# Six layers over 96 tiles: the four MLP groups of a layer moved from behind its sixteen attention tiles into the periods of the stream, and v's projection into the time of the exponentials

**Profile.** One profiled execution on the slowest core, in us unless ns is written; L12 is line 12 of the kernel. 1 busy time (PEld: TensorE's weight loads), 2 busy tenths in 40 slices (PEclk: granted clock), 3 DMA queues, 4 the chain that ended last, 5 costly groups with the idle time before them and its releaser, 6 DMA issues. The chain is left out here.

```text
span 3940.4 us, 106843 instructions
## 1 busy us (share of the span) xinstructions
PE 2811.7 (71%) x40482; PEld 1837.8 (47%) x40483; DVE 3024.3 (77%) x5520; ACT 2885.5 (73%) x5591; POOL 790.9 (20%) x502
## 2 busy tenths in 40 slices
PE   5366665556655665688878887887788778877887
PEld 2144444444444444455545553555355545544554
DVE  5998989999899889677757766776677667757774
ACT  4999999999999999467646764676477657755764
POOL 0000000000000000143323322342334233423331
PEclk7565656666666666699989998998899999999998
DMA  0000000000000000122212221222122122212221
GB/s 24 3 7 7 8 7 8 8 7 7 7 7 7 7 7 4 49 54 58 60 45 48 58 65 33 55 57 63 39 54 56 54 50 54 57 48 53 56 54 62
DMA packets 92776, 138.95 MB, mean 35 GB/s; under 512 B 32672, under 2 KB 34976, under 8 KB 91168
## 3 DMA queue, kind: packets, MB, share of 16 engines
q1 hardware_dynamic: 92448, 134.54, 14.4%
HBM read 23.27 MB, written 1.05 MB: 6 GB/s over the span
## 5 line engine op out<-in xcount | busy, mean ns | idle before, releaser
L423 ACT ACTIVATE junk_act<-scores,points 128x1024 bf16<-128x1024 f32 x512 | 581.1, 1139 | 21.1 <-DVE points L500 21.1
L371 PE MATMUL ps<-q_stack,k_stack 72*128 72x128 bf16 x2048 | 402.7, 285 | 179.1 <-ACT exps_t_a L438 175.9
L358 PE MATMUL ps<-k_stack,q_stack 72*128 72x512 bf16 x512 | 226.3, 559 | 418.8 <-DMA k_stack<-k_parts 224.6
L1174 PE MATMUL ps<-w_qkv,x_tile 128*128 128x512 f32 x768 | 401.0, 649 | 143.1 <-DVEq L1532 71.4
L1394 ACT ACTIVATE exps_b<-ps,less_max,rnorm_q_scaled 128x64 f32<-128x64 f32 x1536 | 464.1, 440 | 27.3 <-DVE less_max L1548 24.1
L1128 POOL TENSOR_TENSOR k_cos<-k_normed,rotary_scaled 128x1024 f32<-128x1024 f32 x96 | 225.8, 2352 | 1153.3 <-DVE k_normed L1517 890.0
L373 PE MATMUL ps<-minus_ident,drops 128*128 128x128 bf16 x2048 | 405.9, 286 | 0.0
L371 PEld LDWEIGHTS ps<-q_stack,k_stack 72*128 72x128 bf16 x2048 | 271.4, 134 | 254.7 <-issue 239.7
L1544 DVE TENSOR_REDUCE max_b<-ps 128x16 f32<-128x1024 f32 x96 | 117.6, 1225 | 328.0 <-PE ps L1214 328.0
L438 ACT ACTIVATE exps_t_a<-ps 128x512 f32<-128x512 f32 x512 | 281.7, 589 | 94.6 <-PE ps L373 94.5
L1372 ACT ACTIVATE squares<-ps 128x1024 f32<-128x1024 f32 x192 | 196.5, 1024 | 190.4 <-PE ps L1174 163.9
(11 more groups left out here) (207 smaller groups left out, 6470.0 us busy)
## 6 DMA issues: line engine op xcount, KB each, us to landing
v_windows<-v_tok SPq DMA_DIRECT2D x1536, 64.0 KB
w_qkv<-b_wqkv SPq DMA_DIRECT2D x7, 1536.0 KB, 6.7
q_stack<-q_parts SPq DMA_DIRECT2D x288, 16.0 KB
k_stack<-k_parts SPq DMA_DIRECT2D x288, 16.0 KB
w_o<-b_wo SPq DMA_DIRECT2D x7, 512.0 KB, 3.5
w<-b_w SPq DMA_DIRECT2D x7, 341.0 KB, 3.1
w<-b_w SPq DMA_DIRECT2D x7, 192.0 KB, 3.0
x<-x_t SPq DMA_DIRECT2D x1, 1024.0 KB, 5.0
```

The costliest lines, as they stand in the source:

```text
L358: mm = nc.tensor.matmul(ps[:, BANK * (2 * (j % 2) + h):BANK * (2 * (j % 2) + h + 1)], qs[:, n % SLOTS, P * j:P * (j + 1)], ks[:, n % SLOTS ...
L371: nc.tensor.matmul(out, ks[:, n % SLOTS, P * c:P * (c + 1)], qs[:, n % SLOTS, P * j:P * (j + 1)], start=True, stop=False)
L423: nc.scalar.activation(junk_a[:, j % 2, :], S[:, g, j, :], ACT.Sign, bias=at, accum_out=cnt[:, g, k, j:j + 1]).then_inc(s_ct, 1)
L1174: mm = nc.tensor.matmul(ps[:, BANK * i:BANK * (i + 1)], xst[:, p1, :], w_qkv[:, BANK * i:BANK * (i + 1)], start=True, stop=True)
```

**Old kernel.**

| | before |
|---|---|
| measured time, median of 3 | 3947.71 us |
| profiled execution: its time, its span | 3942.18 us, 3940.4 us |
| PE busy | 2811.7 us (71%) |
| DVE busy | 3024.3 us (77%) |
| ACT busy | 2885.5 us (73%) |
| POOL busy | 790.9 us (20%) |
| mean granted TensorE clock | 0.805 |

**Computes.**

```python
def attn_layer(x, Wqkv, qs, ksc, Wo):            # 16 heads of 64
    q, k, v = jnp.split(x @ Wqkv, 3, -1)
    q = rotary(l2norm(q) * qs); k = rotary(l2norm(k) * ksc)
    out = local_attention(q, k, v)               # windows of 32, each sees itself and the one before
    return out @ Wo
def ffn_layer(x, g, bln, W1, b1, W2, b2):        # 128 -> 2 x 341 -> 128
    xn = (x - mu) / jnp.sqrt(var + 1e-05) * g + bln
    a, gate = jnp.split(xn @ W1 + b1, 2, -1)
    return a * jax.nn.gelu(gate, approximate=False) @ W2 + b2
for i in range(6):
    x = attn_layer(shift_tokens(x), ...) + x
    x = ffn_layer(shift_tokens(x), ...) + x
```

**Patch.** The six layers become one stream of 96 periods. The four MLP groups are spread over the periods: in a group's four periods TensorE takes in turn its down projection, its mean, its variance and the spread of its reciprocal deviation (with the gate and up projections of chunks 0 and 1 behind, and chunk 2 at the start of the next period). These use one bank of the ring ("side"), which must be read before the probabilities are turned. A tile of the next layer waits only for its own group. The variance is now one column per token, its reciprocal root comes from the same Newton steps as the norms of q and k, and a diagonal matrix spreads it. In each period v's projection moves up, before q's, and ScalarE empties it between two halves of the exponentials; the output projection moves behind both. VectorE begins a period with the products of q's rotation, ahead of the maxima, and takes the row sums before it normalises k. The weights of q, k and v load apart, and rotary tables are rescaled by eighths. The periods are unrolled sixteenfold, with a loop over layers 1 to 4. Lines taken out are mostly left out below, since the functions above show them.

```diff
         ring = lambda i: ps[:, BANK * (4 + i % 2):BANK * (5 + i % 2)]
+        side = ring(1)
...
-        for n_ in range(TILES + 1):
-            in_period = ((CT_, n_ - 1), (PT_, n_), (TQ_, n_ + 1), (TK_, n_ + 1), (V_, n_ + 2))
-            USES += [(what, t) for what, t in in_period if 0 <= t < TILES]
+        for n_ in range(ALL + 1):
+            in_period = ((CT_, n_ - 1), (V_, n_ + 2), (PT_, n_), (TQ_, n_ + 1), (TK_, n_ + 1))
+            USES += [(what, n) for what, n in in_period if 0 <= n < ALL]
...
+        def layers(eng, prologue, period):
+            prologue()
+            for t in range(TILES):
+                period(0, t)
+            with eng.Fori(1, DEPTH - 1) as l:
+                for t in range(TILES):
+                    period(l, t)
+            for t in range(TILES + DRAIN):
+                period(DEPTH - 1, t)
...
+                def mean(m):
+                    pe.wait_ge(s_x, 2 * m + 2)
+                    nc.tensor.matmul(side, M["mean_w"][:], xs[:], start=True, stop=True).then_inc(s_mean, 1)
+                def variance(m):
+                    pe.wait_ge(s_xq, m + 1)
+                    for c in range(4):
+                        mm = nc.tensor.matmul(side[:, 16 * c:16 * (c + 1)], xq[:, P * c:P * (c + 1)], M["mean_w"][:, 0:16],
+                                              start=True, stop=True)
+                    mm.then_inc(s_var, 1)
+                def rstd_by_token(m):
+                    pe.wait_ge(s_dg, m + 1)
+                    nc.tensor.matmul(side, M["mean_w"][:], dg[:].rearrange("p c k -> p (c k)"),
+                                     start=True, stop=True).then_inc(s_bc, 1)
+                def gate_up(m, c):
+                    o, n_ = CH[c]
+                    if c:
+                        pe.wait_ge(s_ge, 3 * m + c)
+                    nc.tensor.matmul(ring(0)[0:n_, :], w1[:, DI + o:DI + o + n_], xl[:], start=True, stop=True).then_inc(s_g, 1)
+                    if c:
+                        pe.wait_ge(s_h, 3 * m + c)
+                    nc.tensor.matmul(ring(1)[0:n_, :], w1[:, o:o + n_], xl[:], start=True, stop=True).then_inc(s_a, 1)
+                def down(m):
+                    pe.wait_ge(s_h, 3 * m + 3)
+                    for c, (o, n_) in enumerate(CH):
+                        mm = nc.tensor.matmul(side, w2[0:n_, c, :], hid[0:n_, c, :], start=(c == 0), stop=(c == 2))
+                    mm.then_inc(s_o, 1)
...
+                def period(l, t):
+                    n, j = TILES * l + t, t % 4
+                    m = group(l, t, 1 if j else 2)
+                    if within(l, t):
+                        scores(l, t)
+                    if j == 0 and m is not None:
+                        gate_up(m, 2)
+                    if within(l, t - 1):
+                        if j == 0 and m is not None:
+                            pe.wait_ge(s_ge, 3 * m + 3)
+                            pe.wait_ge(s_h, 3 * m + 3)
                         turn_ctx(l, t - 1)
+                    if within(l, t + 2):
+                        project_v(l, t + 2)
+                    if within(l, t + 3):
+                        project(l, t + 3, 0)
+                    if m is not None:
+                        if within(l, t + 2):
+                            pe.wait_ge(s_c, emptied(V_, l, t + 2, 1))
+                            pe.sem_inc(M["passed"], 1)
+                        elif within(l, t - 1):
+                            pe.wait_ge(s_c, emptied(CT_, l, t - 1, 1))
+                            pe.sem_inc(M["passed"], 1)
+                        (down, mean, variance, rstd_by_token)[j](m)
+                    if within(l, t - 1):
                         project_out(l, t - 1)
+                    side_free = (((s_fo, G), (s_xc, 0), (s_ve, 0), (s_rd, 0))[j])
+                    if within(l, t):
+                        if within(l, t - 1):
+                            pe.wait_ge(s_yo, n + 1)
+                        if m is not None:
+                            pe.wait_ge(side_free[0], m + 1 + side_free[1])
+                            pe.sem_inc(M["passed"], 1)
+                        turn_probs(l, t)
+                        probs_v(l, t)
+                    if within(l, t + 1):
+                        turn_q(l, t + 1)
                         turn_k(l, t + 1)
+                    gates = j == 3 and m is not None
+                    if within(l, t + 3):
+                        project(l, t + 3, 1)
+                    if gates:
+                        pe.wait_ge(s_xn, m + 1)
+                        if within(l, t + 1):
+                            pe.wait_ge(s_c, emptied(TK_, l, t + 1, 1))
+                        elif within(l, t):
+                            pe.wait_ge(s_c, emptied(PT_, l, t, 1))
+                        pe.sem_inc(M["passed"], 1)
+                        gate_up(m, 0)
+                        gate_up(m, 1)
...
+                    n, at = TILES * l + t, (t % QT) * P
+                    act.wait_ge(s_fo, G * (l + t // TILES) + t % TILES // 4 + 1)
+                    act.sem_inc(M["passed"], 1)
                     act.wait_ge(s_v, 2 * n + 2)
...
+                def exps(l, t, half):
+                    if half == 0:
+                        act.wait_ge(s_sub, TILES * l + t + 1)
+                        act.sem_inc(M["passed"], 1)
+                    for h in range(BH // 2 * half, BH // 2 * (half + 1)):
                         at = BANK * (6 + h % 2) + 2 * WIN * (h // 2)
                         ins = nc.scalar.activation(pe_[:, h, :], ps[:, at:at + 2 * WIN], ACT.Exp, bias=less[:, h:h + 1],
+                                                   scale=rq[:, t % 2, h:h + 1])
                         if h % (BH // 2) == BH // 2 - 1:
                             ins.then_inc(s_e, 1)
...
+                def gelu(m, c):
+                    o, n_ = CH[c]
+                    act.wait_ge(s_g, 3 * m + c + 1)
+                    nc.scalar.activation(gel[0:n_, c, :], ring(0)[0:n_, :], ACT.Gelu,
+                                         bias=b1[0:n_, 3 + c:4 + c]).then_inc(s_ge, 1)
...
+                def period(l, t):
+                    j = t % 4
+                    m = group(l, t, 1 if j else 2)
+                    if within(l, t + 2):
                         squares(l, t + 2, 1)
+                    if within(l, t + 1):
+                        halo(l, t + 1)
+                    if within(l, t + 3):
+                        stage(l, t + 3)
+                    if j == 0 and m is not None:
+                        gelu(m, 2)
+                    if within(l, t - 1):
+                        turned_out(CT_, l, t - 1, lambda c: ct[:, c, :])
+                    if within(l, t):
+                        exps(l, t, 0)
+                    if within(l, t + 2):
+                        v_out(l, t + 2)
+                    if within(l, t):
+                        exps(l, t, 1)
+                        turned_out(PT_, l, t, lambda c: pt[:, c, :])
+                    if within(l, t + 3):
                         squares(l, t + 3, 0)
+                    if within(l, t + 1):
+                        qk_out(l, t + 1)
+                    if j == 0 and group(l, t, 1) is not None:
+                        shifted(l, t, group(l, t, 1))
+                    if j == 1 and m is not None:
+                        squared(m)
+                    if j == 3 and m is not None:
+                        gelu(m, 0)
+                        gelu(m, 1)
...
+                def centred(m):
+                    dve.wait_ge(s_mean, m + 1)
+                    V.tensor_tensor(xc[:], xs[:], side, ALU.subtract).then_inc(s_xc, 1)
+                def variance_out(m):
+                    dve.wait_ge(s_var, m + 1)
+                    V.tensor_scalar(ss[:, 2 * BH:], side[:, 0:64].rearrange("p (c r) -> p c r", r=16)[:, :, 0], EPS, None,
+                                    ALU.add).then_inc(s_ve, 1)
+                def diagonal(m):
+                    V.tensor_tensor(dg[:], M["ident"][:].unsqueeze(1).to_broadcast([P, 4, P]),
+                                    yr[:, 2 * BH:].unsqueeze(2).to_broadcast([P, 4, P]), ALU.mult).then_inc(s_dg, 1)
+                def normed(m):
+                    dve.wait_ge(s_bc, m + 1)
+                    V.scalar_tensor_tensor(out=xc[:], in0=side, scalar=float(P), in1=xc[:],
+                                           op0=ALU.mult, op1=ALU.mult).then_inc(s_rd, 1)
+                def hidden(m, c):
+                    o, n_ = CH[c]
+                    dve.wait_ge(s_a, 3 * m + c + 1)
+                    dve.wait_ge(s_ge, 3 * m + c + 1)
+                    V.scalar_tensor_tensor(out=hid[0:n_, c, :], in0=ring(1)[0:n_, :], scalar=b1[0:n_, c:c + 1],
+                                           in1=gel[0:n_, c, :], op0=ALU.add, op1=ALU.mult).then_inc(s_h, 1)
+                def mlp_added(t, m):
+                    b, at = group_at(t, 2)
+                    dve.wait_ge(s_o, m + 1)
```

(221 more changed lines are left out.)

490 lines of the change are left out of this document (175 added, 315 removed).

**Estimate beforehand.** Engines coupled in a ring, VectorE's chain about 16.0 us, TensorE becoming a co-limit. Layers of 342 against 378.64 us save about 218 us; less 45 us for fill and drain, about 173 us: 3775 us, range 3670 to 3870.

**Outcome.** The edit cost 3.7% of the run time.

| | before | after |
|---|---|---|
| measured time, median of 4 runs | 3944.91 us | 4088.62 us (4080.33 to 4099.52) |
| ratio, 95% interval | | 1.0366 [1.0332, 1.0400] |
| profiled execution: its time, its span | 3942.18 us, 3940.4 us | 4099.52 us, 4097.3 us |
| PE, DVE, ACT busy | 2811.7, 3024.3, 2885.5 us | 2864.1, 2968.7, 2862.4 us |
| mean granted TensorE clock | 0.805 | 0.797 |

The last two lines are worked out from the starts of the mask matmuls, one pair to a period. In the new kernel such a period also carries a quarter of an MLP group, so the mean of all sixteen periods, 403.6 / 16 = 25.2 us, is what the forecast's 21.4 us has to be held against.

A forecast was written before the change was run, and what follows sets the result against it.

The forecast's parts named there:

- the forecast's 21.4 us: Average period forecast for the changed kernel, over four periods with the MLP in them; it makes 342 us per layer.
- The boundary between layers: MLP phase with the stream's emptying and filling around it, about 78 us per layer; removed five times, its work put into periods.
- plain period: Attention period without the MLP crossings, put at 18.5 to 19 us in the new order, against 18.76 us before.
- The small operation that scales q's norms: VectorE's scaling of 16 columns, 1.46 us before, should be shorter right behind k's norm.
- the fill and the drain of the stream: One filling and one emptying of the whole stream, about 45 us to be paid back from about 218 us saved.
- two crossings of 5 us: Gate, gelu, hidden and up crossing between engines, with a 1.28 us activation table load each way: some 5 us each.
- the 12 us of TensorE's work on the MLP: Per group, in four periods: gate, up and down 9.2 us, mean, variance and spread some 3 us more.
- the filled gap: VectorE's 2.73 us of idle time, filled with q's products; part returns as a wait for the later output projection.
- The way to the other side: In-order queues serialise gate, gelu and hidden in crossing periods: average 24 us, whole about 4010 us; slower given 0.07.

**Why the prediction was wrong.**

The forecast was 3775 us (3670 to 3870), faster by 173 us; the chip gave 4088.62, slower by 144.

**The main cause** is v's place. With v's projection and its emptying alone put back to the end of the period, and all else of the change kept, the kernel took 3793.52 us, 0.9622 [0.9579, 0.9665] of the time before, inside the range that was forecast for the whole change. So the stream of 96 tiles with the MLP in its periods was worth 151 of the 173 us forecast, and v's new place took 295 us away.

**What was right.** The boundary between layers was worth removing: a layer went from 376.6 to 349.7 us in the kernel with v at the end, where the forecast had 342. Its average period was 349.7 / 16 = 21.9 us, against the 21.4 forecast with the MLP in it. A plain period is one without gate and up; most of these took 17.7 to 19.1 us in layers 1 to 4, and the rest, nearly all with a gap in TensorE's code, 21 to 23. The small operation that scales q's norms did get shorter behind k's norm, from 1.06 us on average to 0.165.

That this kernel comes within 19 us of the forecast is in part luck. Six layers at 26.9 us less would be 161 us, where the forecast had 218, and 151 were measured; so by this rough sum the fill and the drain of the stream cost some 10 us and not 45, and the two misses partly cancel. Nor do the forecast's 21.4 us contain all of its own terms: plain periods of 18.5 to 19 us and two crossings of 5 us in every four give 21.0 to 21.5, and the 12 us of TensorE's work on the MLP, which the forecast had worked out, are in it at nothing without a reason; with them it would be 24.0 to 24.5. With v at the end this term did little harm, as the 21.9 show.

**The step that failed** is the one on the plain period. The prediction saw that VectorE would meet the output projection later, "behind v, q and the side matmul", and charged only "part of the filled gap" for it: 18.5 to 19 us. It counted TensorE's own work in front of the output projection, and left out what that work waits for. In the new order the ring of two banks passes from the turned context to v and then to the side matmul and the output projection. v is emptied by ScalarE only after the first half of the exponentials, and these wait for the scores, their maxima and the scaling. So the output projection, which before waited only for the turned context, hung behind half of the softmax, and with it the addition on VectorE, the turn of the probabilities, and the next period. TensorE waited 153.8 us for v's emptying in the six layers; with v back at the end it was 0.2.

With the MLP left out, a period of tiles 2 to 11 took 19.7 us with this order (one run), and the average of all sixteen was 326.6 / 16 = 20.4 us. With the MLP in, the loss is larger: the plain periods averaged 23.4 us, against 19.2 with v at the end, and the two of every four that carry gate and up 27.1 against 24.5.

Where the 295 us lay can be read by setting TensorE's account in the changed kernel beside that with v at the end, in the two profiled executions. Their spans differ by 310.6 us. Of these 19.6 lie ahead of the first period, in code that is the same in both, and 291.0 behind it.

- Waits for v's emptying: 153.8 against 0.2 us.
- Waits for the next layer's weights of v: 37.1 against 1.8 us, since v of the first tile now came earlier in its period while its load still queued behind the windows of v.
- Waits that nothing in the profile explains, most of them for instructions: 179.7 against 135.6 us.
- Waits for the added output projection: 77.2 against 56.8 us.
- Busy time from the first period on: 1853.6 against 1789.6 us for the same matmuls; the clock records have some 300 us at the lower of its two levels in the 96 periods against 164.
- Against this, v at the end waits 38.3 us more for exponentials.

That makes 153.6 + 35.3 + 44.1 + 20.4 + 64.0 - 38.3 = 279.1 of the 291.0 us. It tells where the time lay, and not what caused each part.

**A second wait hung on the first.** The scaling of the maxima, 16 columns on VectorE, took 1.17 us on average, up to 2.35, where it had taken 0.35: it ended when an instruction of GpSimd's rotation of k ended. GpSimd starts when TensorE has turned the last k, and with v's projection gone from behind that turn, the next scores and maxima came while GpSimd was still at work. With a second buffer for the rotated k, which lets GpSimd start earlier, the changed kernel took 4019.14 us, 69.5 less; with v at the end the same buffer gave nothing (3795.90 against 3793.52). The Trainium skill, "GPSIMD Engine Reference" (Specifications), says that GpSimd's SBUF interfaces are shared with VectorE and that VectorE's instructions with two SBUF inputs contend. This trace agrees: the scaling has two SBUF inputs, and took 2.30 us beside GpSimd's addition against 0.17 to 0.32 without.

**What the prediction didn't have at all** is that TensorE waits for its code. Unrolling the old kernel's loop of two periods on every engine, with nothing else changed, cost it 1.0180 [1.0142, 1.0217], about 71 us, with single gaps of up to 2.4 us inside a stream of small matmuls, the longer ones 1.2 to 1.6 us behind a 16 KB packet of instructions. It isn't the main cause: the kernel with v at the end has the same sixteenfold code and is faster than before. In the stream without the MLP, a loop in TensorE's program removed most of the gaps and brought no time (3646.23 against 3621.44 us, one run each), while TensorE's wait for v rose. The Trainium skill, "Runtime: NRT & Kernel Launch" (Instruction fetch mechanics), says that crossing a 16 KiB block of instructions is "mostly hidden". For this stream of small matmuls the 71 us say otherwise.

**The way to the other side** that the prediction named was that the in-order queues serialise gate, gelu and hidden in the crossing periods, the two of every four that carry them, and lift the average period to 24 us (its 4010 us should be about 4025 by its own terms). The average did rise, to 25.2 us, but this was not the way: in the changed kernel the plain periods lost more than the crossings. With v at the end the crossings still took 21.7 to 30 us against 17.9 for a plain period without a gap, on average 6.6 us more where 5 was forecast, and that kernel is faster all the same.

What stays open: how the 295 us divide between the wait itself and the lower clock and code gaps that came with it, since no run held the clock fixed; whether v's early projection on TensorE would do harm without its emptying between the exponentials, since no run moved one without the other; and what the code gaps still cost in the kernel with v at the end, since the four periods of an MLP group were not tried as a loop.

**What to carry to other kernels.**

When an operation is moved into another engine's idle time, follow the buffer that it passes through: whoever uses that buffer next inherits its place in the emptying engine's queue, here the output projection behind half of the exponentials. A long in-order loop is priced by which wait ends last at each handover, not by the sum of what each engine does. A change that joins two ideas is best timed with either of them alone: here the stream with the MLP in it brought 151 us, and v's new place on top of it cost 295.

**What the runs showed of the hardware that was not expected.**

A gap in TensorE's code was followed by a stretch at a lower clock. In the kernel with v at the end, the granted clock of two stretches, one before such a gap and one behind it (us; busy times of PE, PEld, DVE, ACT, POOL; clock; DMA):

```profile
2557.00:2567.00 10.00, 8.60 (x169) 6.27 (x167) 7.18 (x13) 8.38 (x24) 4.41 (x4) 1.00 0.39 94
2572.00:2578.30 6.30, 6.30 (x22) 4.22 (x21) 3.62 (x5) 2.98 (x5) 2.28 (x1) 0.57 0.01 3
```

and TensorE's matmuls there:

```profile
2559.33 1.09 PE L1237 MATMUL ps<-ident,ctx_b 128*128 128x128 f32 x8
...
2571.50 0.63 PE L1262 MATMUL ps<-v_windows,exps_t 64*32 64x64 f32 x19 [2.42 <-issue]
2572.06 1.97 PE L1237 MATMUL ps<-ident,q_rotated 128*128 128x128 f32 x8
2573.87 1.97 PE L1237 MATMUL ps<-ident,k_sin 128*128 128x128 f32 x8
```

Behind the idle 2.42 us eight transposes take 1.97 us in place of 1.09: the clock granted between 2572.0 and 2578.3 was 0.57, so mostly the lower of its two levels, 1.2 GHz, where it was 1.00 (2.4 GHz) before. These two turns and the projection of v behind them, 2.84 us in place of 1.98, lose about 2.6 us, so that this gap cost about its own length again. It is not so with every gap: of 33 over 1.5 us in the multiplications with v in this kernel, 18 saw the clock at the lower level before they ended or within 1 us behind.

A tiny instruction can wait long: in the changed kernel VectorE's scaling of 16 columns lasted 2.30 us, until GpSimd's addition ended, and the whole of it counts as busy time.
